# Row sums by DMA instead of TensorE, and an earlier start of the next batch's first tile, in a four-layer graph kernel

**Profile.** The page is one execution under the profiler, slowest core; times in us unless marked ns, Lnnn a source line. Parts: engine busy times, 40 slices in busy tenths (PEclk is TensorE's granted clock), DMA queues, the critical chain, the costliest instruction groups (busy, mean ns, idle before and its releaser), DMA issues. The chain is left out here.

```text
span 2461.9 us, 31940 instructions
## 1 busy us (share of the span) xinstructions
PE 2302.7 (94%) x11576; PEld 1319.6 (54%) x11616; DVE 1763.3 (72%) x3726; ACT 1400.8 (57%) x1730; POOL 846.1 (34%) x665
## 2 busy tenths in 40 slices
PE   6899998999989998899998999889998899988998
PEld 5258452674526745267452774427744277542763
DVE  2989448894588935889369883688836988378884
ACT  6677166671666716666167662666526675266750
POOL 1802327023370234602346023550235503264042
PEclk9999999999999999999999999999999999999999
DMA  8500274002740027300372003720127101371000
GB/s 285 186 1 1 78 235 155 1 1 78 252 137 1 1 95 252 120 1 1 110 253 103 1 14 111 257 86 1 41 96 262 69 1 52 97 267 52 1 1 9
DMA packets 70334, 231.43 MB, mean 94 GB/s; under 512 B 40614, under 2 KB 41508, under 8 KB 48676
## 3 DMA queue, kind: packets, MB, share of 16 engines
q1 hardware_dynamic: 70180, 229.40, 27.4%
HBM read 225.18 MB, written 4.19 MB: 93 GB/s over the span
## 5 line engine op out<-in xcount | busy, mean ns | idle before, releaser
L993 DVE TENSOR_TENSOR adj_lo<-adjT,adj_hi 128x1024 fp32r<-128x1024 f32 x512 | 638.8, 1281 | 67.1 <-PE ps L430 42.3
L735 ACT ACTIVATE adj_hi<-adjT 128x1024 fp32r<-128x1024 f32 x512 | 540.9, 1060 | 200.0 <-PE ps L430 198.2
L428 PE MATMUL ps<-adj_hi,msg_hi 128*128 128x512 f32 x1024 | 412.5, 403 | 11.6 <-DVE adj_lo L993 9.4
L1107 POOL TENSOR_TENSOR rstd<-var,neghalf 128x4 f32<-128x4 f32 (+1 forms) x136 | 146.9, 1080 | 747.9 <-DVE var L853 660.3
L430 PE MATMUL ps<-adj_hi,msg_lo 128*128 128x512 f32 x1024 | 400.1, 391 | 0.0
L429 PE MATMUL ps<-adj_lo,msg_hi 128*128 128x512 f32 x1024 | 399.3, 390 | 0.0
L690 ACT ACTIVATE ps<-ps 128x1024 f32<-128x1024 f32 x256 | 259.3, 1016 | 145.3 <-PE ps L468 145.3
L1124 POOL TENSOR_TENSOR work<-rows,adjT 128x1024 f32<-128x1024 f32 x128 | 302.4, 2363 | 64.1 <-DMA rows<-in_adj 48.1
L895 DVE SCALAR_TENSOR_TENSOR work<-ps,work 128x1024 f32<-128x1024 f32 x256 | 304.0, 1223 | 15.5 <-ACT ps L690 2.2
L709 ACT ACTIVATE work<-ps 128x512 f32<-128x512 f32 x96 | 57.2, 595 | 431.3 <-PE ps L416 368.5
L1166 POOL TENSOR_TENSOR xb<-boutb,mask 128x256 f32<-128x256 f32 x32 | 50.5, 1578 | 724.3 <-DVE msg_lo L998 724.3
(11 more groups left out here) (99 smaller groups left out, 2578.2 us busy)
## 6 DMA issues: line engine op xcount, KB each, us to landing
rows<-in_adj SPq DMA_DIRECT2D x168, 1024.0 KB, 4.9
rows<-in_adj SPq DMA_DIRECT2D x56, 768.0 KB, 4.2
xa<-in_x SPq DMA_DIRECT2D x32, 128.0 KB, 2.5
out_x<-xb SPq DMA_DIRECT2D x32, 128.0 KB, 5.4
adjT<-in_L_gnn_U SPq DMA_DIRECT2D x1, 128.0 KB, 2.8
w<-in_L_gnn_W SPq DMA_DIRECT2D x2, 64.0 KB
b1b<-in_L_gnn_b SPq DMA_DIRECT2D x1, 64.0 KB
b2b<-in_L_gnn_b SPq DMA_DIRECT2D x1, 64.0 KB
```

The costliest lines, as they stand in the source:

```text
L428: pe.matmul(ps[:, g, :], msg_hi[:, k, :], adj_hi[:, h, o, :], start=(k == 0), stop=False)
L735: act.activation(adj_hi[:, n % HI_SLOTS, :, :], piece(n), ACT.Copy).then_inc(hi_ready, 1)
L993: dve.tensor_sub(adj_lo[:, n % LO_SLOTS, :, :], piece(n), adj_hi[:, n % HI_SLOTS, :, :].bitcast(fp32)).then_inc(lo_ready, 1)
```

**Timings so far.**

- Time, median of three: 2463.45 us
- Profiled execution, its time and its span: 2464.15 us, 2461.9 us
- TensorE matmul busy: 2302.7 us (94%)
- VectorE busy: 1763.3 us (72%)
- ScalarE busy: 1400.8 us (57%)
- GpSimd busy: 846.1 us (34%)
- Granted TensorE clock: 0.99
- HBM read, written: 225.18 MB, 4.19 MB

**Task.**

```python
for each of 8 batches (N = 2048 nodes, C = 64 features, adj is N x N fp32):
    # layer 0
    K = 0.5 * (adj + adj.T) * sigmoid(U @ U.T)
    d = rsqrt(maximum(K.sum(-1), 1e-12))
    x = layernorm(x + w_scale * ((K * d[:, None] * d[None, :]) @ x))
    # layer 1
    h = relu(adj @ (x @ W0 + b0)); h = relu(adj @ (h @ W1 + b1)); h = relu(adj @ (h @ W2 + b2))
    x = layernorm(x + (h @ Wout + bout) * nodemask)
    # layer 2, deg = adj.sum(axis=0)
    x = layernorm(x + ((adj @ x) / deg) @ W_neighbors + x @ W_self + bias)
    # layer 3, a = adj + I, dinv = a.sum(-1) ** -0.5
    x = layernorm(x + relu((dinv[:, None] * a * dinv[None, :]) @ (x @ W_l3)))
```

**Modification.** The last four rows are flipped in the order 15, 14, 13, 12. Row 4 is loaded into work buffer 3, which is free early, and the slots of the other rows and the order of the work buffers follow from that. The first half of the first tile (logits, sigmoid, add, weighing) is made before the last sum of layer 3, when rows 0 to 11 are in adjT. The late flips of tile 0 move to tiles 1 and 2. The row sum matmuls go; SyncE issues 32 DMAs per batch that turn 128 sums each from one partition to a column. GpSimd no longer makes bout times mask plus x; VectorE adds bout, and then multiplies by the mask and adds x per tile. Group 1 of layer 1's layer norm moves behind the last wide tile. The wait for the stores moves from SyncE to VectorE.

```diff
-    T_LOADS = T // SLOTS
-    K_LOADS = (T - SLOTS) // SLOTS
-    LOADS = T_LOADS + K_LOADS
+    EXTRA = SLOTS
+    T_ORDER = [*range(T - SLOTS), *range(T - 1, T - SLOTS - 1, -1)]
+    WORK_OF = (3, 1, 2, 0)
     LEFT = [0] * 5 + [G] * 7 + [2 * G] * 4
-    FLIPS = [(I, LEFT[I] + h * (T - LEFT[I]) // 2, LEFT[I] + (h + 1) * (T - LEFT[I]) // 2)
-             for I in range(T) for h in range(2)]
+    FLIPS = [(LEFT[I] + h * (T - LEFT[I]) // 2, LEFT[I] + (h + 1) * (T - LEFT[I]) // 2)
+             for I in T_ORDER for h in range(2)]
     LATE = [(I, at) for I in range(T - 1, T - SLOTS - 1, -1) for at in range(0, LEFT[I], G)] + \
         [(I, 0) for I in range(T - SLOTS - 1, 4, -1)]
-    LATE_AT = [2, 3, 3] + [1] * 7 + [0] * (T - 10)
+    LATE_AT = [(0, 0), (2, 3), (1, 2)] + [(1, 0)] * 7 + [(0, 0)] * (T - 10)
...
-    OUT_AFTER, SUM_AFTER, VAR_AFTER, NORM_AFTER = (18, 20), (21, 25), (22, 26), (24, 28)
+    OUT_AFTER, SUM_AFTER, VAR_AFTER, NORM_AFTER = (18, 20), 21, 22, 25
...
+        def K_slot(J):
+            return (T + 2 - J) % SLOTS
+
+        def T_slot(I):
+            if I >= T - SLOTS:
+                return K_slot(I)
+            return I if I < EXTRA else (I - 1) % SLOTS
+
+        T_uses = [[I for I in T_ORDER if I != EXTRA and T_slot(I) == s] for s in range(SLOTS)]
+        K_uses = [[J for J in range(T - SLOTS - 1, -1, -1) if K_slot(J) == s] for s in range(SLOTS)]
+
         def T_loaded(b, I):
-            return DMA * (b * LOADS + (I // SLOTS + 1))
+            s = T_slot(I)
+            return DMA * (b * (len(T_uses[s]) + len(K_uses[s])) + T_uses[s].index(I) + 1)
 
         def K_loaded(b, J):
+            s = K_slot(J)
             if J >= T - SLOTS:
                 return T_loaded(b, J)
-            return DMA * (b * LOADS + (T_LOADS + (T - SLOTS - 1 - J) // SLOTS + 1))
+            return DMA * (b * (len(T_uses[s]) + len(K_uses[s])) + len(T_uses[s]) + K_uses[s].index(J) + 1)
+
+        def T_home(I):
+            return work[:, WORK_OF[0], :] if I == EXTRA else rows[:, T_slot(I), :]
 
...
             def load_T(b, I):
-                if I >= SLOTS:
-
-                    sp.wait_ge(row_flipped, b * 2 * T + 2 * (I - SLOTS + 1))
+                if I == EXTRA:
+
+                    if b:
+                        sp.wait_ge(k_used, (b - 1) * T + T - WORKS + 1)
+                    sp.dma_start(T_home(I), rows_of(b, I)).then_inc(extra_loaded, DMA)
+                    return
+                at = T_uses[T_slot(I)].index(I)
+                if at:
+
+                    gone = T_ORDER.index(T_uses[T_slot(I)][at - 1])
+                    sp.wait_ge(row_flipped, b * 2 * T + 2 * (gone + 1))
                 at = 0 if I >= T - SLOTS else LEFT[I] * P
-                sp.dma_start(rows[:, I % SLOTS, at:N], rows_of(b, I)[:, at:N]).then_inc(row_loaded[I % SLOTS], DMA)
-
...
+                if not last:
+                    load_T(b + 1, EXTRA)
+                for g in range(NG):
+                    sp.wait_ge(agg_ready, b * AGG_ALL + (AGG_L1 + g + 1))
+                    for half in range(2):
+                        at = (half + 1) * C - 1
+                        for c in range(G):
+                            t = g * G + c
+                            sp.dma_start(half_sums[:, half, t:t + 1], agg[at:at + 1, g % 2, c * P:(c + 1) * P],
+                                         allow_slow_non_contiguous=True).then_inc(sums_turned[g % 2], DMA)
                 if not last:
...
+            def logits(b, i, h):
+
+                J = T - 1 - i
+                if i == 0 and h == 1:
+                    pe.wait_ge(adjT_ready, (b + 1) * 2 * T)
+                elif h == 1 or i >= 2:
+                    pe.wait_ge(k_ready, b * 2 * T + (2 * (i - 1) + h + 1))
+                bank = 4 + 2 * h if i or h else 1
+                for q in range(2):
+                    at = (2 * h + q) * GN
+                    last = pe.matmul(ps[:, bank + q, :], ustat[:, J * P:(J + 1) * P], umov[:, at:at + GN],
+                                     start=True, stop=True)
+                last.then_inc(logits_done, 1)
+
...
-                    for c in range(G):
-                        at = (g % 2) * G + c
-                        last = pe.matmul(ps[:, g // 2 * 2, at:at + 1], agg[:, g % 2, c * P:(c + 1) * P], sel[:, :],
-                                         start=True, stop=True)
-                    last.then_inc(rowsum_done, 1)
...
+                        if (g, k) == L3_POST_AFTER[2] and not is_last:
+
+                            logits(b + 1, 0, 0)
+                for n in range(len(FLIP_AFTER), T):
                     if not is_last:
-                        flip_row(b + 1, I)
...
-                act.wait_ge(rowsum_done, b * NG + 1)
+                act.wait_ge(sums_turned[0], DMA * 4 * G * b + DMA * 2 * G)
...
+                            if n == FLIP_AFTER.index(L3_POST_AFTER[2]):
+                                sigmoid(b + 1, 0, 0)
...
+            def add_columns(i, lo, hi):
+                J = T - 1 - i
+                return dve.tensor_add(work[:, WORK_OF[i % WORKS], lo:hi], rows[:, K_slot(J), lo:hi], adjT[:, J, lo:hi])
+
+            def weigh(b, i, h):
+
+                dve.wait_ge(sigmoid_done, b * 2 * T + (2 * i + h + 1))
+                J = T - 1 - i
+                bank = 4 + 2 * h if i or h else 1
+                part = work[:, WORK_OF[i % WORKS], h * HALF:(h + 1) * HALF]
+                dve.scalar_tensor_tensor(part, ps[:, bank:bank + 2, :].rearrange("p a n -> p (a n)"), 0.5, part,
+                                         ALU.mult, ALU.mult, accum_out=kpart[:, J, h:h + 1]).then_inc(k_ready, 1)
+
+            def begin_first_tile(b):
+
+                dve.wait_ge(row_loaded[K_slot(T - 1)], K_loaded(b, T - 1))
+                dve.wait_ge(adjT_ready, b * 2 * T + 2 * (T - SLOTS))
+                add_columns(0, POOL_COLS, (T - SLOTS) * P)
+                dve.wait_ge(pool_added, b * T + 1)
+                weigh(b, 0, 0)
+
...
-                add_row(0)
+                    add_columns(i, POOL_COLS, N).then_inc(dve_added, 1)
+
+                dve.wait_ge(adjT_ready, (b + 1) * 2 * T)
+                add_columns(0, (T - SLOTS) * P, N).then_inc(dve_added, 1)
                 restart()
+                add_row(1)
                 for i in range(T):
                     J = T - 1 - i
-                    dve.wait_ge(pool_added, b * T + (i + 1))
                     dve.wait_ge(dve_added, b * T + (i + 1))
-                    for h in range(2):
-                        dve.wait_ge(sigmoid_done, b * 2 * T + (2 * i + h + 1))
-                        part = work[:, i % WORKS, h * HALF:(h + 1) * HALF]
-                        dve.scalar_tensor_tensor(part, ps[:, 4 + 2 * h:6 + 2 * h, :].rearrange("p a n -> p (a n)"),
-                                                 0.5, part, ALU.mult, ALU.mult,
-                                                 accum_out=kpart[:, J, h:h + 1]).then_inc(k_ready, 1)
+                    if i:
+                        dve.wait_ge(pool_added, b * T + (i + 1))
+                        weigh(b, i, 0)
+                    weigh(b, i, 1)
                     dve.wait_ge(k_ready, b * 2 * T + (2 * i + 2))
                     dve.tensor_scalar(deg[:, J:J + 1], kpart[:, J, 0:1], kpart[:, J, 1:2], DEG_EPS,
                                       ALU.add, ALU.max).then_inc(deg_ready, 1)
-                    if i + 1 < T:
+                    if i >= 1 and i + 1 < T:
                         add_row(i + 1)
...
+                    for half in range(2):
+                        dve.wait_ge(sums_turned[half], DMA * 4 * G * (b + 1))
+                    link(dve.scalar_tensor_tensor(rowsum[:, :], half_sums[:, 0, :], 1.0, half_sums[:, 1, :],
+                                                  ALU.add, ALU.add))
...
+                        if layer == 1 and n == SUM_AFTER:
+                            sum_L1(b, 0, result, seen)
+                        if layer == 1 and n == VAR_AFTER:
+                            variance(yv_L1[0])
+                        if layer == 1 and n == NORM_AFTER:
+                            normalise(b, X_L1, 0, xa, yv_L1)
+                for g in range(1, NG):
+                    sum_L1(b, g, result, seen)
+                    layer_norm(b, X_L1, g, xa, yv_L1)
...
-            def sum_L1(b, g, result, seen, grp):
-                mask_b = mask[:, b, :] if isinstance(b, int) else \
-                    mask[:, bass.ds(b, 1), :].rearrange("p a t -> p (a t)")
+            def sum_L1(b, g, result, seen):
                 r = result(X_L1, g, 4 + g % 2)
-                dve.tensor_mul(yv_L1[g % 2], r, over(grp(mask_b, g))).then_inc(post_read, 1)
+                dve.tensor_add(yv_L1[g % 2], r, boutb[:, :].unsqueeze(1).to_broadcast([P, G, C]))\
+                    .then_inc(post_read, 1)
                 seen(X_L1, g)
-                dve.wait_ge(x1m_ready, b * NG + (g + 1))
-                link(dve.tensor_add(yv_L1[g % 2], yv_L1[g % 2], x1m[:, g * G:(g + 1) * G, :]))
```

(140 more changed lines are left out.)

90 lines of the change are left out of this document (34 added, 56 removed).

**Outcome.** Change in run time: -2.3%.

The kernel after takes 2408.59 us (median of four, 2406.02 to 2410.25) against 2464.14 us for the kernel before in the same comparison: 0.9774 of it, with a 95% interval of 0.9757 to 0.9791.

A forecast was written before the change was run, and what follows sets the result against it. TensorE was taken to set the pace in layer 1's first product, VectorE at the change of batch. The terms -29 - 7 + 4 = -32 us gave 2431 us, range 2413 to 2449.

The forecast's parts named there:

- The wide products: First product of layer 1: TensorE sets the pace; only the row sum passes between its passes were counted as gain.
- The row sums: First product of layer 1: deleting four row sum groups per batch saves about 29 us; 32 small DMAs per batch should fit.
- the strongest case on the other side: Element-wise DMAs take over 1.5 us each to issue, holding the third hidden product some 5 us per batch: about 2475 us.
- The change of batch: Before layer 3's last sum: VectorE's idle time takes first-tile work; 0.8 us gained per batch, about 7 us with the first.
- the spill of VectorE's work: Before layer 3's last sum: some 0.9 of the first tile's 1.9 us spill over and delay that sum.
- Behind the wide tiles: Layer 1: bias and mask on VectorE and group 1 finished behind the tiles lose 0.5 us per batch, 4 us in all.

**Why the prediction was right or wrong.**

The direction was right, the size was not: 32 us less were forecast, 55.6 us less were measured. The change has two main parts of equal size. The row sum passes that left TensorE gave 27.5 us, which the prediction had. VectorE's relief in the wide products of layer 1 gave 27.4 us, which it did not have: that is the step that failed. The smaller terms nearly cancel.

**The wide products, the miss.** The prediction took them as TensorE's and gave them nothing but the row sum passes. It listed the new place of group 1's norm and the bias and mask on VectorE as costs alone ("0.5 us lost per batch"), and had no term for GpSimd's work that goes away. In truth TensorE waited there for VectorE. A wide tile takes TensorE 1.36 us, and VectorE's subtractions for it come every 1.17 us when nothing disturbs them, so that VectorE has 0.2 us to spare per tile. Two things used that up:

- GpSimd's eight operations per batch (bout times mask plus x) slowed eight subtractions beside them from 1.22 us to 1.63 to 1.76 us. With that work left out of the kernel before, the wide passes of the profiled execution were 11.7 us shorter and a subtraction went from 1281 to 1222 ns on average.
- The sum and norm of group 1, some 3 us of VectorE, stood between the last tiles. With them alone moved behind the last tile, the wide passes were 16.0 us shorter, with the subtractions still at 1280 ns.

With both, the kernel before took 2439.76 us against 2464.79, and its wide passes were 27.4 us shorter. The page of before held a warning: the weight loads of the wide passes were idle for 78.3 us, 24.9 of them until ScalarE's high part was there. An average share of 94% for TensorE hid it, and so did the subtractions' mean of 1281 ns against 1222 undisturbed, as it spreads the loss of eight over 64.

The Trainium skill, in "SBUF — State Buffer", section "SBUF: two separate sides", says that VectorE and GpSimd share a pair of ports as an exclusive lock that one of them holds for a whole instruction, and that this holds for VectorE operations with two SBUF inputs beside a GpSimd operation that reads SBUF. The trace agrees that both sides pay: the subtractions take 1.63 to 1.76 us instead of 1.22, and GpSimd's add of 128x256 takes 1.60 us there and 0.73 us in another stretch (its bias add of the same shape). It does not agree that the hold lasts for a whole instruction. GpSimd's operations, with one subtraction beside each, started every 1.62 us. One after the other they would have needed 1.22 + 0.73 = 1.95 us, an estimate that takes the multiplication to be as long as the add. So VectorE was held for a part of the time only: it lost 3.8 us beside 12.7 us of GpSimd.

**The row sums, right.** Forecast: 29 us from the passes that go, with the small DMAs fitting into the slack. The row sums by DMA alone in the kernel before gave 28.8 us by the times, and 20.5 + 7.0 = 27.5 us by the stages. That the DMAs fit was argued from 8.87 us for four stores, which is no pace: a store takes 0.44 us to issue (median), and the fourth waited for its data. An issue of the small DMAs took 0.60 us and a landing 2.1 us. They fitted, but not by much: in batch 1 of the kernel after the eighth had landed 0.4 us before the copy that needs it, and ScalarE waited for them 0.4 us in the whole run. The danger named as the strongest case on the other side, over 1.5 us per issue, did not come; the longest single issue took 1.70 us.

**The change of batch, right in sign, half the size.** The idle time of VectorE before the last sum of layer 3 was to take the first half of the next batch's first tile. Forecast: 0.8 us gained per batch and 7 us with batch 0. Measured in the stages: 6.2 us gained in layer 0, 4.9 us lost in layer 3, and 2.5 us gained in batch 0, which is 3.8 us. The step that failed is the count of VectorE's work alone; TensorE's part was put at nothing. First, the last sum of layer 3 comes 0.66 us later. With the early work of VectorE and GpSimd moved behind the layer norm, and the early logits left where they are, it came only 0.2 us sooner again, so most of the delay is not the spill of VectorE's work that the prediction had named (0.9 us). Second, by the second tile's first weighing 9.44 us had passed since the last sum of layer 3, against 11.58 us before, but three waits for sigmoids in the next tiles (1.9 us in batch 1) took more than half of that gain back. With two late flips put back at the first tile, layer 0 (from the last sum of layer 3 to the next batch's first product of layer 1) was 5.8 us shorter in the trace, some 4 us of it by the flips and the rest by the granted clock: it took 72.5 us in two batches at 1.00 and at least 73.4 us in the others at 0.98. The time was 2402.5 us against 2408.6 us for the kernel after, but the intervals overlap. The early start is worth its work. With it moved behind the layer norm the kernel took 2432.1 us and lost 3.8 us per change of batch, of which 2.07 us are a second GpSimd add that then met the normalisation and 1.7 us the work itself.

**Behind the wide tiles, right.** The bias and mask on VectorE and the late group 1 were to cost 4 us; the stage from the wide passes' end to the end of layer 2's product grew by 3.1 us.

**The range** was built around terms that I had counted. It had no room for a term left out, and the missing 27 us put the time 4 us below its lower end.

**What to carry to other kernels.**

Before a stage is called TensorE's, compare its time per tile with that of each feeder, in that stage: with 1.36 us against 1.17 us there is little room for 3 us of other work or for a neighbour that slows the feeder, even where TensorE is busy for 94% of the run. When work moves away from a feeder or from GpSimd beside it, put the relief into the sum, not only the cost at the new place. Small transposing DMAs are a cheap way to take tiny matmuls out of TensorE's stream where their result is needed later. And before a difference in a stage that an edit does not touch is called noise, look at its granted clock.

**What the runs showed that I had not expected.**

- GpSimd beside VectorE costs VectorE, and in the wide products both. Two GpSimd adds of 2.3 us stretched four normalisations from 0.98 to 5.08 us, one add to 3.01 us; eight operations of 128x256 slowed eight subtractions by 34 to 44%.
- 128 single elements from one partition to 128 took 0.60 us to issue and 2.1 us to land (1.9 to 3.3).
- The stretch from the first product of layer 1 to the first hidden product took about 22.5 or about 24.1 us, from batch to batch in one execution, and 25.4 us in single batches of two kernels. The granted clock goes with it. Batches 1 and 0 of the kernel before, and batch 1 of the kernel with group 1 moved (its span in us, and behind the busy times the clock):

```profile
424.52:448.68 24.16, 24.16 (x104) 7.78 (x104) 22.92 (x74) 17.99 (x20) 3.31 (x4) 0.93 0.00 1
122.21:144.68 22.47, 22.47 (x105) 7.38 (x105) 21.23 (x73) 17.98 (x20) 3.31 (x4) 1.00 0.00 1
421.73:447.12 25.39, 25.39 (x104) 7.89 (x104) 24.16 (x75) 17.99 (x20) 3.31 (x4) 0.88 0.00 1
```

  At 2.4 GHz throughout the stretch takes 22.47 us; a short fall to 1.2 GHz within it adds some 1.6 us, and a longer one 2.9 us. TensorE had stood idle several times just ahead of the stretch and was busy without a break in it; but that was so with and without the fall, and why some batches have it is open. The kernel without GpSimd's work had three such stretches at 22.47 us and the kernel before had one, which is 3.4 of its 18.8 us. The totals of single parts (18.8, 24.7) add to more than the 25.0 us of both together, while their wide stages (11.7, 16.0, 27.4) add up; so I rest the shares on the stages.
